# Two attentions on two halves of TensorE's rows, in an attention sandwich on one core

## The chip, the core and the metric

The kernel runs on one NeuronCore of a Trainium2 chip. Its time is the device time of one execution in microseconds (us). It has five engines: TensorE (PE) for matmuls, VectorE (DVE), ScalarE (ACT), GpSimd (POOL) and SyncE (SP), which here issues every DMA. Matmuls read SBUF (128 partitions) and write PSUM; the rows of TensorE's array are the partitions of its two operands, so a matmul whose operands lie on partitions 64 to 113 uses rows 64 to 113. Engines run on their own and wait for each other through semaphores.

## What is computed

The reference, cut to what matters (16 batches of 256 tokens, 128 features, 16 heads of 8):

```python
def attn(x):                                  # "A"
    q, k, v = heads(x @ Wq.T), heads(x @ Wk.T), heads(x @ Wv.T)
    p = softmax(einsum('bqhd,bkhd->bhqk', q, k) / sqrt(128))
    return einsum('bhqk,bkhd->bqhd', p, v)
def ffn_block(x):
    n1 = ln(x) * g1 + b1
    w = softmax(mean(n1, 1) @ rw + rb)        # weights of the 2 inner attentions
    for m in (0, 1):                          # "B0" and "B1", with own weights and biases
        o[m] = mha_m(n1) @ wo[m] + bo[m]
    x = x + w[0] * o[0] + w[1] * o[1]
    # then: ln, a router over 8 experts, the 2 best experts (128-256-128, gelu), added up
x = x + layernorm(attn(layernorm(x)))
x = x + layernorm(ffn_block(layernorm(x)))
```

So each batch has three attentions: the outer one, A, and the two inner ones, B0 and B1. There are 48 of them, called instances here.

## The kernel before

**Instances and slots.** The instances run in the order A0, A1, A2, B0(0), B1(0), A3, B0(1), B1(1), A4 and so on. The kernel is a pipeline of slots. In a slot one instance is attended (its softmax is made), the next one has its row maxima found, and the last one's last quarter of probs times V is finished. SLOTS lists the three of the main loop: "B0" (attend B0, maxima of B1), "B1" (attend B1, maxima of the A three batches on), "A" (attend that A, maxima of the next B0). step(k) runs them for k = 0 to 12, ten of these in a hardware loop; START and TAIL are the slots ahead of it and behind it. In the tail "first B0" to "last B0" are five slots that attend one inner attention and find the maxima of another, B0 and B1 in turn, and "last B1" attends alone.

**Three bf16 parts.** Queries and keys are kept to fp32 accuracy as three bf16 parts. project makes them on PE, ACT copies them out of PSUM, split_step (on DVE or POOL) makes the parts, store_parts writes the parts to a scratch in DRAM, and stack_heads reads them back with six DMAs, stacked on 48 partitions of qs and ks (RUNS says which part lies where), so that one bf16 matmul gives the six products of parts that are needed. qs and ks have three buffers each, a ring over the instances.

**Scores twice.** scores (s) multiplies query stack by key stack, on partitions 0 to 125 (SHIFT is 126): the 48 of the stack and 78 rows that were cleared to zero once. DVE takes the maximum of each row (maxima, line 1060); make_shift turns maxima into two bf16 numbers each; PE transposes them (shift0 and shift1, for heads 0 to 7 and 8 to 15; line 657), ACT copies them (save_shift, line 859), and shift_rows sends them by DMA to partitions 126 and 127 of qs, where ks has ones. shifted_scores (e) then multiplies all 128 partitions, with keys and queries exchanged, which gives scores less their maximum, transposed; ACT takes exp of them (line 846), and probs_v multiplies with V, in four strips of 32 columns of the array (line 747).

**Order on PE.** For each head of a slot: shifted_scores of the attended instance (two matmuls of 256 columns), scores of the other (two as well), after each odd head one quarter-step of probs_v (eight fp32 passes), and then what TENSOR_WORK lists for that head: shift transposes, projections, values, transposes of outputs and norms (fp32, on all 128 rows). Scores and shifted scores each have two PSUM banks, so head h waits for the maximum, or the exp, of head h - 2.

**Order on SyncE.** All DMAs are issued by SP in program order. In each slot run_slot issues the second half of the shift rows of the attended instance, the first half of the shift rows of the next, a store_parts and a stack_heads; stack_heads waits until the ring's former user has been attended:

```python
wait(sp, parts_out[r], 16 * (turn3(kind, k, off) + 1))
wait(sp, e_ready, 16 * (i - 2))
```

**The start.** DVE clears the six stacks (line 1292) between the parts of the first three layernorms; SP and PE wait for these clears (semaphore zeroed). POOL fills constants meanwhile.

Of the kernel before, what the change touches and what calls it, by code (L numbers as in the profile page):

```python
# [36 lines left out]
U32 = mybir.dt.uint32  # L37
AX_X = mybir.AxisListType.X

NB, T, D = 16, 256, 128  # L40
# [9 lines left out]

VW, VSTEP, ODD = 32, 36, 16
HEAD_ORDER = [half + 2 * g + odd for half in (0, HALF) for odd in range(2) for g in range(4)]
SHIFT = 126

RUNS = ((0, 1), (1, 2), (3, 3))

# [70 lines left out]
def known(k):  # L127
    return isinstance(k, int)


def real(k, off):

    return not known(k) or 0 <= k + off < NB


def place(kind, k, off):

    if known(k):
        return PLACE[(kind, k + off)]
    return 3 * k + 3 * off + {"A": -4, "B0": 3, "B1": 4}[kind]  # L140


def ring3(kind, k, off):

    return PLACE[(kind, k + off)] % 3 if known(k) else {"A": 2, "B0": 0, "B1": 1}[kind]


def turn3(kind, k, off):

    return PLACE[(kind, k + off)] // 3 if known(k) else k + off + {"A": -2, "B0": 1, "B1": 1}[kind]  # L150
# [10 lines left out]
def wait(eng, sem, value):  # L161

    if not (known(value) and value <= 0):
        eng.wait_ge(sem, value)
# [23 lines left out]
def sandwich_kernel(nc, x, w_proj, w_out, cols, rows, ffn_rw, ffn_rb, fw1, fw2, out):  # L188
    ctx = ExitStack()
    with ctx:  # L190
# [3 lines left out]
        def sem(name):  # L194
            return ctx.enter_context(nc.semaphore(name))
# [74 lines left out]
        wp_a_in = sem("wp_a_in")  # L270
        x_in = [sem(f"x_in{i}") for i in range(3)]
        passed = {e: sem(f"passed_{e}") for e in ("dve", "pool", "sp")}
        zeroed = sem("zeroed")
        ones_in = sem("ones_in")
        pool_const = sem("pool_const")
        xn = sem("xn")
# [91 lines left out]
        def _(sp):  # L368
# [14 lines left out]

            def ones_rows(i):

                sp.dma_start(ks[i][SHIFT:SHIFT + 2, :, :], onerow[:, :].rearrange("p (h n) -> p h n", h=H)).then_inc(ones_in, 16)

            def shift_rows(k, kind, off, half):

                i = place(kind, k, off)  # L390
                wait(sp, shift_out, 2 * i + half + 1)
                sp.dma_start(qs[ring3(kind, k, off)][SHIFT:SHIFT + 2, half * HALF:(half + 1) * HALF, :],
                             shiftrow[:, half, :]).then_inc(shift_in[half], 16)

            def store_parts(k, kind, off):
# [6 lines left out]
            def stack_heads(k, kind, off):  # L402
                i, r = place(kind, k, off), ring3(kind, k, off)
                wait(sp, parts_out[r], 16 * (turn3(kind, k, off) + 1))
                alone(sp, passed["sp"])
                wait(sp, e_ready, 16 * (i - 2))
                for c, n in RUNS:
                    for dst, first in ((qs, 0), (ks, 6 - n)):
                        sp.dma_start(dst[r][KD * c:KD * (c + n), :, :],
                                     scratch[r, first:first + n].rearrange("c d h n -> (c d) h n")).then_inc(stacked[r], 16)  # L410

            def step(k):
# [29 lines left out]

            for b in range(2):
                store_parts(0, "A", b)
                sp.wait_ge(zeroed, 2 * b + 2)
                stack_heads(0, "A", b)
            sp.wait_ge(onerow_set, 1)
            sp.wait_ge(zeroed, 6)
            for i in range(3):
                ones_rows(i)  # L450
            shift_rows(0, "A", 0, 0)
# [168 lines left out]
        def _(pe):  # L620
# [89 lines left out]
                            last = pe.matmul(o[:, e], ct[e][:, q * 128:(q + 1) * 128], wo[:, e, :], start=False, stop=(e == NM - 1))  # L710
                    last.then_inc(mix_ps, 1)

            def scores(k, kind, off, h):
                i, r = place(kind, k, off), ring3(kind, k, off)
                if h == 0:
                    pe.wait_ge(stacked[r], 96 * (turn3(kind, k, off) + 1))
                wait(pe, s_max, 16 * i + h - 1)
                for q in range(QT):
                    last = pe.matmul(s_ps[h % 2][:, q * T:(q + 1) * T], qs[r][0:SHIFT, h, q * 128:(q + 1) * 128],  # L719
                                     ks[r][0:SHIFT, h, :], start=True, stop=True)  # L720
                last.then_inc(s_ready, 1)

            def shifted_scores(k, kind, off, h):
                i, r = place(kind, k, off), ring3(kind, k, off)
                if h % HALF == 0:
                    pe.wait_ge(shift_in[h // HALF], 16 * (i + 1))
                wait(pe, e_done, 16 * i + h - 1)
                for q in range(QT):
                    last = pe.matmul(e_ps[h % 2][:, q * T:(q + 1) * T], ks[r][:, h, q * 128:(q + 1) * 128],  # L729
                                     qs[r][:, h, :], start=True, stop=True)  # L730
                last.then_inc(e_ready, 1)

            def probs_v(k, kind, off, quad, q):

# [23 lines left out]

            def run_slot(k, name, attend, maxima, last):
                for h in heads_of(attend, maxima, last):  # L760
                    if attend and real(k, attend[1]):
                        shifted_scores(k, *attend, h)
                    if maxima and real(k, maxima[1]):
                        scores(k, *maxima, h)
                    if h in (1, 3) and last and real(k, last[1]):
                        probs_v(k, *last, 3, h // 2)
                    if h % 2 and h >= 5 and attend and real(k, attend[1]):
                        probs_v(k, *attend, (h - 5) // 4, (h - 5) // 2 % 2)
                    for when, stage, kind, off, bank in TENSOR_WORK[name]:
                        if when == h and real(k, off):  # L770
                            work(k, stage, kind, off, bank)

            for slot in START:
                if slot[0] == "turn to B":
                    pe.wait_ge(row3_in, 16 * 3)
                if slot[0] == "maxima A0":
                    pe.wait_ge(zeroed, 6)
                if slot[0] == "attend A0":
                    pe.wait_ge(ones_in, 16 * 3)
                    pe.wait_ge(const_in, 16 * 7)  # L780
                run_slot(0, *slot)
            run_steps(pe, step)
# [271 lines left out]
        def _(dve):  # L1054
# [73 lines left out]
            def norm_x(k, off, part):  # L1128
                b = k + off
                if part == 0:  # L1130
                    if known(k):
                        dve.wait_ge(x_in[(b > 0) + (b > 2)], 16)
                    stats(xn, NX * b, 0, tile_at(xs, b), "x")
                elif part == 1:
                    aggregate(xn, NX * b, 2, "x")
                else:
                    wait(dve, xt_ps, b)
                    scale_to(xn, b, "x", tile_of(u0), tile_at(xs, b))
# [149 lines left out]
                            what(k, *args)  # L1288


            def clear(stack):
                dve.memset(stack[:, :, :].bitcast(U32), 0).then_inc(zeroed, 1)

            for b in range(3):
                if b == 0:
                    clear(qs[b])
                norm_x(0, b, 0)
                norm_x(0, b, 1)
                if b > 0:
                    clear(qs[b])  # L1300
                norm_x(0, b, 2)
                if b == 1:
                    for n in range(3):
                        split_parts(0, "A", 0, n)
                clear(ks[b])
            for slot in START:
                if slot[0] == "attend A1":
                    dve.wait_ge(const_in, 16 * 7)
# [106 lines left out]
```

## Time and profile before

| | |
|---|---|
| median of 3 runs | 944.78 us (943.86 to 945.4) |
| profiled execution | 943.48 us |
| its span in the trace | 941.5 us |
| mean granted clock of TensorE | 0.986 |
| PE busy | 854.9 us (91%) |
| DVE busy | 721.6 us (77%) |
| ACT busy | 633.5 us (67%) |
| POOL busy | 263.9 us (28%) |

The span is what the trace covers; the profiled execution took 2 us more than that. Busy time is the union of an engine's instructions. PE's instructions are pipelined, and their durations overlap, so that the distance from one start to the next says more than a duration. Rows of the trace give the start in us, the duration, the engine, the line of the kernel, and out<-in by the names of the tiles; x2 stands for two instructions merged; in brackets stands the idle time before, and what ended it. PEld are weight loads. SPq rows are DMA issues.

### The profile page before, as it was taken

Reading aid. Unit: us, or ns where it says so; the run is one execution under the profiler, and the core shown is the slowest. Engines: PE = TensorE matmul, PEld = TensorE weight load, DVE = VectorE, ACT = ScalarE, POOL = GpSimd, SP = SyncE. Lnnn points to the kernel's source line nnn. Section 1 sums busy time; section 2 is a strip of 40 time slices with the busy share of each in tenths; the row PEclk is TensorE's granted clock in tenths of the full one; section 3 lists DMA queues with packets and bytes.
Section 4 is the critical chain, followed back from the end, with each engine's and each line's share of the span. In section 5 each row is a group of like instructions: output and inputs, shape, how many; then the busy total and the mean of one; then the engine's idle time right before and its main releaser. Section 6 shows DMA issues by size and latency. Waiting matters only on the chain.

```text
span 941.5 us, 25099 instructions
## 1 busy us (share of the span) xinstructions
PE 854.9 (91%) x7652; PEld 506.5 (54%) x7652; DVE 721.6 (77%) x1865; ACT 633.5 (67%) x1384; POOL 263.9 (28%) x412
## 2 busy tenths in 40 slices
PE   3687599999999999999999999999999997878995
PEld 2343255555555556555556555555555553534885
DVE  7684688878888878888887878787978785753666
ACT  2167277777778777777777777777777765647652
POOL 5102423232324232323233333323222122100233
PEclk9999799999999999999999999999999999989999
DMA  5423543534253433434343342534344223220011
GB/s 151 89 36 110 110 76 74 81 69 83 53 90 62 86 66 78 75 68 83 69 73 79 68 85 51 92 58 77 63 83 73 53 53 68 51 36 3 12 39 40
DMA packets 56533, 65.17 MB, mean 69 GB/s; under 512 B 5723, under 2 KB 50396, under 8 KB 51868
## 3 DMA queue, kind: packets, MB, share of 16 engines
q1 hardware_dynamic: 56482, 64.52, 36.2%
q8 instruction: 28, 0.46, 0.2%
q14 instruction: 23, 0.19, 0.1%
HBM read 42.69 MB, written 20.97 MB: 68 GB/s over the span
## 4 chain that ended last, share of the span: by engine, by line
PE 67%; DMA 14%; DVE 6%; issue 6%; ACT 3%; POOL 2%; DVEq 1%; SPq 1%; POOLq 0%; ACTq 0%
PE e_ps L729 18%; PE o_ps L747 18%; PE s_ps L719 15%; DMA qs<-shiftrow 10%; PE miscX L645 3%; PE miscY L670 3%; DMA ks<-part_scratch 3%; PE miscX L710 2%; DVE rowmax L1060 2%; PE miscY L657 2%; PE miscY L676 2%; PE miscX L701 1%; ACT probs L846 1%; DMA part_scratch<-parts 1%; PE o_ps L803 1%
## 5 line engine op out<-in xcount | busy, mean ns | idle before, releaser
L1060 DVE TENSOR_REDUCE rowmax<-s_ps 128x2 f32<-128x512 f32 x768 | 515.0, 685 | 155.9 <-PE s_ps L719 149.9
L846 ACT ACTIVATE probs<-e_ps 128x512 f32<-128x512 f32 x768 | 445.2, 597 | 193.6 <-PE e_ps L729 188.5
L719 PE MATMUL s_ps<-ks,qs 126*128 126x256 bf16 x1536 | 301.2, 278 | 31.8 <-DMA ks<-part_scratch 23.8
L729 PE MATMUL e_ps<-qs,ks 128*128 128x256 bf16 x1536 | 298.6, 276 | 15.2 <-DMA qs<-shiftrow 10.6
L747 PE MATMUL o_ps<-probs,vext 128*32 128x256 f32 x3072 | 246.1, 392 | 0.1
L729 PEld LDWEIGHTS e_ps<-qs,ks 128*128 128x128 bf16 x1536 | 118.4, 98 | 156.6 <-ACT probs L846 83.3
L719 PEld LDWEIGHTS s_ps<-ks,qs 126*128 126x128 bf16 x1536 | 148.7, 99 | 65.3 <-DVE rowmax L1060 20.8
L747 PEld LDWEIGHTS o_ps<-probs,vext 128*32 128x32 f32 x3072 | 60.6, 108 | 82.1 <-issue 77.1
L355 POOL TENSOR_TENSOR rest<-qk,parts 128x512 f32<-128x512 f32 x46 | 54.0, 1175 | 135.7 <-ACT parts L879 135.7
L363 POOL TENSOR_TENSOR parts<-rest,parts 128x512 bf16<-128x512 f32 x46 | 53.3, 1159 | 3.7
L531 POOL TENSOR_SCALAR var_epsa<-mva 128x2 f32<-128x2 f32 x16 | 3.5, 220 | 152.2 <-DVE mva L1111 152.2
L852 ACT ACTIVATE heads_out<-o_ps 128x256 f32<-128x256 f32 x96 | 36.3, 378 | 12.9 <-PE o_ps L747 12.9
L645 PE MATMUL miscX<-ident,heads_out 128*128 128x128 f32 x192 | 37.9, 278 | 3.0 <-ACT heads_out L852 1.0
L859 ACT ACTIVATE shiftrow<-miscY 16x256 bf16<-16x256 bf16 x96 | 34.8, 362 | 7.0 <-PE miscY L657 6.5
L670 PE MATMUL miscY<-n1t,wp 128*128 128x256 f32 x128 | 33.9, 388 | 1.3 <-ACT n1t L912 1.3
L803 PE MATMUL o_ps<-probs 128*128 128x128 f32 x256 | 31.9, 278 | 1.6 <-issue 1.1
L531 POOL TENSOR_SCALAR var_epsz<-mvz 128x2 f32<-128x2 f32 x16 | 3.5, 218 | 106.7 <-DVE mvz L1111 106.7
L803 PEld LDWEIGHTS o_ps<-probs 128*128 128x128 f32 x256 | 30.3, 192 | 4.5 <-DVE mvf L1111 2.9
L1084 DVE RECIPROCAL inv<-miscX 128x16 f32<-128x16 f32 x96 | 23.7, 247 | 10.7 <-PE miscX L645 10.7
L657 PE MATMUL miscY<-identb,shift 128*16 128x128 bf16 x192 | 26.9, 222 | 5.3 <-DVE shift L1076 2.6
L645 PEld LDWEIGHTS miscX<-ident,heads_out 128*128 128x128 f32 x192 | 23.7, 140 | 14.6 <-issue 8.7
L879 ACT ACTIVATE parts<-qk 128x512 bf16<-128x512 f32 x48 | 30.7, 640 | 0.3
(127 smaller groups left out, 860.3 us busy)
## 6 DMA issues: line engine op xcount, KB each, us to landing
part_scratch<-parts SPq DMA_DIRECT2D x48, 384.0 KB, 2.6
qs<-part_scratch SPq DMA_DIRECT2D x48, 192.0 KB
ks<-part_scratch SPq DMA_DIRECT2D x48, 192.0 KB
qs<-part_scratch SPq DMA_DIRECT2D x48, 128.0 KB
ks<-part_scratch SPq DMA_DIRECT2D x48, 128.0 KB
qs<-part_scratch SPq DMA_DIRECT2D x48, 64.0 KB
ks<-part_scratch SPq DMA_DIRECT2D x48, 64.0 KB
out<-result SPq DMA_DIRECT2D x16, 128.0 KB, 1.8
```

The lines of the kernel that those rows point to most:

```text
L355: eng.tensor_tensor(both(rest), both(qk), part(r, 0), ALU.subtract).then_inc(split, 1)
L363: eng.tensor_tensor(part(r, 2), both(rest), part(r, 1), ALU.subtract).then_inc(split, 1)
L645: last = pe.transpose(dst[:, q * 128:(q + 1) * 128], src[:, q * 128:(q + 1) * 128], ident[:, :])
L657: last = pe.transpose(ps[0:2 * HALF, q * 128:(q + 1) * 128], shift[:, half, q, :], identb[:, :])
L670: last = pe.matmul(ps[:, j * T:(j + 1) * T], wp[:, 3 * (m + 1) + j, :], (nta if kind == "A" else n1t)[:, :], start=True, stop=True)
L719: last = pe.matmul(s_ps[h % 2][:, q * T:(q + 1) * T], qs[r][0:SHIFT, h, q * 128:(q + 1) * 128], ks[r][0:SHIFT, h, :], start=True, stop=True)
L729: last = pe.matmul(e_ps[h % 2][:, q * T:(q + 1) * T], ks[r][:, h, q * 128:(q + 1) * 128], qs[r][:, h, :], start=True, stop=True)
L747: last = pe.matmul(o[VW * g:VW * (g + 1), 0:T], vext[r][:, tile:tile + VW], probs[:, h, q * T:(q + 1) * T], start=(odd == 0 and q == 0), s ...
L803: last = pe.matmul(o_ps[par][:, q * 128:(q + 1) * 128], hidden[par][:, e, c * T + q * 128:c * T + (q + 1) * 128], w2s[par][:, e, c * D:(c ...
L846: act.activation(probs[:, h, :], e_ps[h % 2][:, :], ACT.Exp).then_inc(e_done, 1)
L852: act.activation(heads_out[:, half, :], o_ps[half][:, 0:T], ACT.Copy).then_inc(o_saved, 1)
L1060: dve.tensor_reduce(rowmax[:, h // HALF, :, h % HALF:h % HALF + 1], s_ps[h % 2][:, :].rearrange("p (q n) -> p q n", q=QT), AX_X, ALU.max). ...
```

## The change

B1, and the instance A1, are stacked on partitions 64 to 111, with their shift rows and ones on 112 and 113; all others on 0 to 47, with shift rows and ones on 48 and 49. Scores are contracted over 48 rows and shifted scores over 50, in place of 126 and 128. Each of the two is issued one matmul at a time: e, s, e, s in place of e, e, s, s. The cleared rows are no longer read, so the clears and their semaphore go. The ones are sent twice to each ks, at both places.

```diff
-SHIFT = 126
+STACK = 48
+HALF_ROWS = 64
+def row_base(kind, k, off):
+    return HALF_ROWS if kind == "B1" or (kind == "A" and known(k) and k + off == 1) else 0
...
             def ones_rows(i):
-                sp.dma_start(ks[i][SHIFT:SHIFT + 2, :, :], onerow[:, :].rearrange("p (h n) -> p h n", h=H)).then_inc(ones_in, 16)
+                for base in (0, HALF_ROWS):
+                    sp.dma_start(ks[i][base + STACK:base + STACK + 2, :, :],
+                                 onerow[:, :].rearrange("p (h n) -> p h n", h=H)).then_inc(ones_in, 16)
...
-                sp.dma_start(qs[ring3(kind, k, off)][SHIFT:SHIFT + 2, half * HALF:(half + 1) * HALF, :],
+                top = row_base(kind, k, off) + STACK
+                sp.dma_start(qs[ring3(kind, k, off)][top:top + 2, half * HALF:(half + 1) * HALF, :],
                              shiftrow[:, half, :]).then_inc(shift_in[half], 16)
...
-                        sp.dma_start(dst[r][KD * c:KD * (c + n), :, :],
+                        sp.dma_start(dst[r][base + KD * c:base + KD * (c + n), :, :],
                                      scratch[r, first:first + n].rearrange("c d h n -> (c d) h n")).then_inc(stacked[r], 16)
...
-                sp.wait_ge(zeroed, 2 * b + 2)
                 stack_heads(0, "A", b)
             sp.wait_ge(onerow_set, 1)
-            sp.wait_ge(zeroed, 6)
...
+            def scores(k, kind, off, h, q):
+                i, r, base = place(kind, k, off), ring3(kind, k, off), row_base(kind, k, off)
+                if q == 0:
+                    if h == 0:
+                        pe.wait_ge(stacked[r], 96 * (turn3(kind, k, off) + 1))
+                    wait(pe, s_max, 16 * i + h - 1)
+                last = pe.matmul(s_ps[h % 2][:, q * T:(q + 1) * T], qs[r][base:base + STACK, h, q * 128:(q + 1) * 128],
+                                 ks[r][base:base + STACK, h, :], start=True, stop=True)
+                if q == QT - 1:
+                    last.then_inc(s_ready, 1)
+            def shifted_scores(k, kind, off, h, q):
...
+                    wait(pe, e_done, 16 * i + h - 1)
+                last = pe.matmul(e_ps[h % 2][:, q * T:(q + 1) * T], ks[r][base:base + STACK + 2, h, q * 128:(q + 1) * 128],
+                                 qs[r][base:base + STACK + 2, h, :], start=True, stop=True)
...
                 for h in heads_of(attend, maxima, last):
-                    if attend and real(k, attend[1]):
-                        shifted_scores(k, *attend, h)
-                    if maxima and real(k, maxima[1]):
-                        scores(k, *maxima, h)
+                    for q in range(QT):
+                        if attend and real(k, attend[1]):
+                            shifted_scores(k, *attend, h, q)
+                        if maxima and real(k, maxima[1]):
+                            scores(k, *maxima, h, q)
...
-            def clear(stack):
-                dve.memset(stack[:, :, :].bitcast(U32), 0).then_inc(zeroed, 1)
```

## Rows read from the trace of the kernel before

**Rows 1.** The page's part 1: busy us, share, instructions.
```profile
PE 854.9 (91%) x7652; PEld 506.5 (54%) x7652; DVE 721.6 (77%) x1865; ACT 633.5 (67%) x1384; POOL 263.9 (28%) x412
```

**Rows 2.** Windows of slots B0, B1, A: length, busy by engine, clock, DMA.
```profile
core 0: us, PE busy (x) PEld busy (x) DVE busy (x) ACT busy (x) POOL busy (x), PEclk, DMA share, GB/s
359.61:375.29 15.68, 15.55 (x157) 9.33 (x153) 13.67 (x38) 11.42 (x24) 4.41 (x6) 1.00 0.43 76
375.29:391.13 15.84, 15.80 (x153) 8.98 (x150) 13.62 (x38) 12.24 (x27) 5.15 (x9) 1.00 0.42 76
391.13:408.32 17.19, 16.66 (x156) 9.97 (x154) 12.94 (x31) 13.51 (x32) 5.36 (x10) 1.00 0.38 70
```

**Rows 3.** Timeline of PE: head 8 of four slots, head 0 at 408.32.
```profile
368.31 0.39 PE L729 MATMUL e_ps<-qs,ks 128*128 128x256 bf16 x2
...
383.59 0.39 PE L729 MATMUL e_ps<-qs,ks 128*128 128x256 bf16 x2
...
400.23 0.39 PE L729 MATMUL e_ps<-qs,ks 128*128 128x256 bf16 x2 [0.53 <-DMA qs<-shiftrow]
...
408.32 0.39 PE L729 MATMUL e_ps<-qs,ks 128*128 128x256 bf16 x2
...
416.94 0.39 PE L729 MATMUL e_ps<-qs,ks 128*128 128x256 bf16 x2
```

**Rows 4.** Timeline of SyncE's issues: first stacking copies of three slots, a store.
```profile
374.59 0.28 SPq L409 DMA_DIRECT2D qs<-part_scratch  x1
...
388.56 0.40 SPq L400 DMA_DIRECT2D part_scratch<-parts  x1
391.30 0.27 SPq L409 DMA_DIRECT2D qs<-part_scratch  x1
...
407.63 0.28 SPq L409 DMA_DIRECT2D qs<-part_scratch  x1
```

**Rows 5.** Chain that ended last: shift rows of slot A, issue to landing.
```profile
394.99 5.19 DMA qs<-shiftrow
```

**Rows 6.** Timeline of PE: the third score pair, probs times V, the next pair.
```profile
408.99 0.38 PE L719 MATMUL s_ps<-ks,qs 126*128 126x256 bf16 x2
409.30 0.64 PE L747 MATMUL o_ps<-probs,vext 128*32 128x256 f32 x8
409.87 0.39 PE L729 MATMUL e_ps<-qs,ks 128*128 128x256 bf16 x2
```

**Rows 7.** Timeline of PE: a projection and what follows; the bias matmul.
```profile
406.13 1.03 PE L670 MATMUL miscY<-n1t,wp 128*128 128x256 f32 x4
407.00 0.38 PE L645 MATMUL miscX<-ident,heads_out 128*128 128x128 f32 x2
...
410.76 0.28 PE L708 MATMUL miscX<-row,ones 3*128 3x256 bf16 x1
410.97 0.71 PE L710 MATMUL miscX<-wo,ct 128*128 128x128 f32 x4
```

**Rows 8.** Timeline of PE's weight loads, 409 to 410.
```profile
408.99 0.10 PEld L719 LDWEIGHTS s_ps<-ks,qs 126*128 126x128 bf16 x1
409.30 0.16 PEld L747 LDWEIGHTS o_ps<-probs,vext 128*32 128x32 f32 x8 [0.21 <-issue]
```

**Rows 9.** Timeline of DVE in slot B0: maxima of heads 8, 12 and 13.
```profile
368.96 0.69 DVE L1060 TENSOR_REDUCE rowmax<-s_ps 128x2 f32<-128x512 f32 x1
...
372.61 1.29 DVE L1060 TENSOR_REDUCE rowmax<-s_ps 128x2 f32<-128x512 f32 x2 [0.21 <-PE s_ps L719]
```

**Rows 10.** Timeline of the start: two clears, POOL's fill, copies of ones.
```profile
8.59 1.76 DVE L1292 MEMSET ks<- 128x2048 uint32 x1 [0.37 <-issue]
...
11.46 1.76 DVE L1292 MEMSET qs<- 128x2048 uint32 x1 [0.38 <-issue]
...
12.27 3.50 POOL L585 MEMSET onerow<- 2x4096 bf16 x1
...
32.39 1.96 SPq L386 DMA_DIRECT2D ks<-onerow  x3
```

**Rows 11.** Chain that ended last: the last stacking copy in the tail.
```profile
784.21 6.82 DMA ks<-part_scratch
```

More of the change, by code:

```diff
@@ L272, in sandwich_kernel @@
         passed = {e: sem(f"passed_{e}") for e in ("dve", "pool", "sp")}
-        zeroed = sem("zeroed")
         ones_in = sem("ones_in")
@@ L406, in stack_heads @@
                 wait(sp, e_ready, 16 * (i - 2))
+                base = row_base(kind, k, off)
                 for c, n in RUNS:
                     for dst, first in ((qs, 0), (ks, 6 - n)):
-                        sp.dma_start(dst[r][KD * c:KD * (c + n), :, :],
+                        sp.dma_start(dst[r][base + KD * c:base + KD * (c + n), :, :],
                                      scratch[r, first:first + n].rearrange("c d h n -> (c d) h n")).then_inc(stacked[r], 16)
@@ L711, in work @@
                     last.then_inc(mix_ps, 1)
[L713 to L731, printed above, removed]
+            def scores(k, kind, off, h, q):
[8 more added lines that the diff above has]
+                    last.then_inc(s_ready, 1)
@@ new lines, in shifted_scores @@
+            def shifted_scores(k, kind, off, h, q):
+                i, r, base = place(kind, k, off), ring3(kind, k, off), row_base(kind, k, off)
+                if q == 0:
+                    if h % HALF == 0:
+                        pe.wait_ge(shift_in[h // HALF], 16 * (i + 1))
+                    wait(pe, e_done, 16 * i + h - 1)
+                last = pe.matmul(e_ps[h % 2][:, q * T:(q + 1) * T], ks[r][base:base + STACK + 2, h, q * 128:(q + 1) * 128],
+                                 qs[r][base:base + STACK + 2, h, :], start=True, stop=True)
+                if q == QT - 1:
+                    last.then_inc(e_ready, 1)
@@ L775, in _ @@
                     pe.wait_ge(row3_in, 16 * 3)
-                if slot[0] == "maxima A0":
-                    pe.wait_ge(zeroed, 6)
                 if slot[0] == "attend A0":
-                    pe.wait_ge(ones_in, 16 * 3)
+                    pe.wait_ge(ones_in, 16 * 6)
                     pe.wait_ge(const_in, 16 * 7)
@@ L1288, in run_slot @@
                             what(k, *args)
-            def clear(stack):
-                dve.memset(stack[:, :, :].bitcast(U32), 0).then_inc(zeroed, 1)
             for b in range(3):
[L1295 to L1301, printed above, removed]
+                for part in range(3):
+                    norm_x(0, b, part)
                 if b == 1:
@@ L1304, in _ @@
                         split_parts(0, "A", 0, n)
-                clear(ks[b])
             for slot in START:
```

## The prediction

> **What bounds the kernel now.** I read the page first, for the share of each engine: TensorE (PE) is busy 91% of the span [rows 1]. That share is no bound by itself, so I cut one period of the main loop into its three slots with the view of windows: PE is busy 15.55 of 15.68 us in slot B0, 15.80 of 15.84 in B1, 16.66 of 17.19 in A, at a granted clock of 1.00 (the 2.4 GHz level), with VectorE (DVE) at 13.67, 13.62 and 12.94 [rows 2]. So PE sets the pace inside a slot, but DVE stands 2 us behind it, and PE waits now and then.
>
> The timeline of PE shows where. I measure from head 8 of one slot to head 8 of the next, because at head 8 PE needs the second half of the shift rows: 368.31 (B0) to 383.59 (B1) is 15.28 us, to 400.23 (A) 16.64, to 416.94 (next B0) 16.71, together 48.63 [rows 3]. The row of 400.23 carries an idle of 0.53 us released by the DMA of the shift rows. SyncE's queue and the chain say why: the six copies that stack the next instance start at 391.30, and the shift rows, issued behind them at 394.99, land 5.19 us later, at 400.18, which is 8.88 after the first copy [rows 4, 5]. For B1 the copies start at 374.59, and head 8 runs at 383.59, 9.00 later. So a second bound lies just under PE: first copy plus 8.9 us gives head 8, however fast PE is. The first copy in turn waits for the last shifted scores of the slot before (B0 to B1, A to B0), or, in B1, for the store at 388.56 that itself stands behind the first half of the shift rows [rows 4].
>
> **What pairing gives on PE.** Shifted scores (e) and scores (s) of one head are four matmuls of 256 columns. From e at 408.32 to the next head's s at 408.99 lie three pairs, 0.67, so 0.22 a pair and 0.11 a matmul [rows 3, 6]. If the halves 0-49 and 64-113 run side by side, a head costs 0.22 in place of 0.44, and 16 heads save 3.5 us a slot. That holds in B0 (attend rows 0, maxima rows 64) and B1 (64 and 0), not in A, where instance A and instance B0 both lie at row 0.
>
> No row of before shows two row halves at once. The nearest is column strips: eight fp32 matmuls of 256 columns in probs times V take 0.57 from 409.30 to 409.87 [rows 6], while four of them on the whole array take 0.87 from 406.13 to 407.00 [rows 7], so eight would take 1.74. Strips do overlap, and their eight weight loads lie within 0.16 us [rows 8]. Bounds for a pair: 0.11 (full overlap) and 0.22 (none). I take 0.11, because the strips come to 0.57 against a floor of 0.44 plus the change of mode priced next. The Trainium skill, TensorEngine Tiling, section Key Properties, says that different tiles can load weights and multiply in parallel; by that the pair is 0.11 as well, and no run here shows it for row halves yet.
>
> **What mode changes cost.** From s at 408.99 to probs times V at 409.30 it is 0.31, where pair to pair is 0.22: 0.09 for going from 128 columns to 32 [rows 6]. The 3-row bias matmul starts at 410.76 and the 128-row one at 410.97, 0.21 for 256 bf16 columns that otherwise cost 0.11: 0.10 for a change of row mode [rows 7]. I take 0.095. Before, scores and the fp32 work (transposes, projections, values) share the 128-row mode; now each border between them is a change. Counted off TENSOR_WORK, a piece after an even head adds two, a piece after probs times V, after the shift transposes or after another piece adds one: B0 5 before head 8 and 4 after, B1 5 and 3, A 4 and 5, so 26 a period, 2.5 us. Bounds: 0, and 0.31 as for the whole step into probs times V.
>
> Against this stands a rule. First the row: a load of s's weights starts at 408.99, together with the s matmuls that run 0.38 from 408.99, both over 126 rows [rows 6, 8]; a load hides behind a matmul in the same rows. The Trainium skill, TensorE: Matmul & The Clock Gate, section What overlaps and what doesn't, says that a load overlaps a running matmul only where the row group differs; the trace disagrees. By the row, slot A keeps its 0.44 a head.
>
> **Sum for one period.** *B0 to B1.* After head 8 DVE decides: its maximum of head 8 starts at 368.96, that of head 13 ends at 372.61 + 1.29 = 373.90, with 0.21 idle between [rows 9], 4.73 us of work. With e and s side by side that of head 8 starts 0.43 after e (now 0.65, less 0.22). The last head's scores wait for the maximum of head 13, at 5.16, and now shifted scores wait with them, because they are interleaved; 0.41 later (as now) the copies start, at 5.57 after head 8 where it was 374.59 - 368.31 = 6.28. Gain 0.71. PE alone would get there at 6.28 - 7 x 0.22 + 4 x 0.095 = 5.1. Behind the new wait stand the exp of ScalarE and probs times V, which run later by as much but set no end here. B1's first half takes 8.30 now, all but covered by the 8.9, so nothing more is won there. *B1 to A.* The store stands behind the shift rows made after head 10: three heads save 0.66, one change of mode costs 0.1, so at most 0.55; ScalarE's order (an exp and the second norm ahead of the shift rows) can keep it at 0. I take 0.35. *A to B0.* Five changes cost 0.48, and the last head's e is ready 0.11 later, as its four matmuls alternate in the same rows. The copies start at 407.63 - 400.23 = 7.40 after head 8, now 7.99; plus 8.88 is 16.87 against 16.71: a loss of 0.1 to 0.2. PE alone would be there at 16.71 - 1.76 + 10 x 0.095 = 15.9: what B0 saves before head 8 meets the copies, which now land last. So 0.71 + 0.35 - 0.1 = 0.96, say 1.0 us a period. The three slots run for k = 0 to 12, 13 periods: 13 us. Bounds: 0 a period, if the waits hold everything, and 2.0, if DVE's and the copies' gates give way by 0.3 a slot.
>
> **The ends.** *Clears.* Six memsets of 1.76 us leave DVE. The one at 8.59 stands ahead of the statistics of the second batch and so ahead of the first store; the one at 11.46 runs beside POOL's fill of onerow (12.27, 3.50), behind which DVE's next step would wait anyway [rows 10]. I take 1.7, bounds 0 and 3.5; the other four lie beside the first store and copies. Three more copies of ones go to SyncE at some 0.65 each (1.96 for three [rows 10]), ahead of the first shift rows; I take 0, as those wait for scores that start later still, and 2.0 if they don't. *A0 and A1 of the start*: DVE bound, 0.8. *Tail*, five paired slots (first B0 to last B0): two begin with PE waiting out a copy (6.82 us at 784.21 [rows 11]) whose issue follows PE through the slot before; 0.75 each for these, 1 to 2 for the three slots that PE paces, less the changes in the last slot: 5, bounds 0 and 11.
>
> Sum: 13 + 1.7 + 0.8 + 5 = 20.5. The profiled execution took 943.48 (span 941.5), 1.3 below the median of 944.78; so about 924 as a median. A change under 0.2% (1.9 us) can't be told from none here. Likeliest case's own range: 908 to 936.
>
> **Rivals.**
> *1. The halves run one after another* (slower). Then only the 26 changes are left. B0 to B1 loses 0.73 (0.38 after head 8, and B1's first half at 8.65 passes the copies), B1 to A 0.2, A to B0 0.96: 1.9 a period, 25 us, with 2 to 3 in the tail, less the clears: 970. For it: no row shows row halves at once. Against it: the column strips. It decides from a pair above 0.18: the 64 pairs of a period then save under 0.04 each, less than the 2.5 us of changes. Chance 0.14.
> *2. All is hidden.* PE saves, but the copies and DVE's order hold every head 8 where it is; only the clears and the start show: 940. For it: head 8 of B1 and A sits on the landing already. Against: the copies start after the last head, which PE itself sets in B0. Chance 0.13.
> *3. More is won.* DVE isn't as tight after head 8 as I read it (part of its 1.29 for two maxima may be waiting), and the period falls by 2 to 3, the tail by 10: 895 to 905. Chance 0.08.
> *4. Loads are no longer hidden in the same rows*, by the rule named above. In slot A 64 loads of 0.1 would stand open, 6.4 us a slot, 83 in all: 1005. The load at 408.99 speaks against it. Chance 0.01.
>
> Forecast 0.64. Faster by over 0.2%: 0.64 + 0.08 + most of rival 2 = 0.80; within 0.2%: 0.05; slower: 0.15. For 8 in 10 the range is 903 to 946: it leaves out rivals 1 and 4 and the far end of rival 3.
>
> **What would show it.** In B0 and B1 the rows of e and s start in pairs 0.11 apart in place of 0.22; in A they alternate at 0.11 a matmul, as now. The step from s to a transpose grows from 0.22 to 0.31. Waits of PE on the shift rows at head 8 grow in B1 and A and appear in B0; waits of s on DVE's maxima appear after head 8. The first store comes 1.7 us earlier. What makes it wrong: pairs at 0.22; changes of mode dearer than 0.1; a granted clock under 1.00 in the loop while PE waits; a landing of the copies that is not 8.9 after the first.

## The result and the profile after

The changed kernel takes 979.81 us (median of 6 runs, 964.08 to 995.79) where the kernel before, timed with it on the same chip, takes 945.09 (942.64 to 951.72). The ratio is 1.0244 [1.0166, 1.0322]: ratios with their 95% intervals, here and below, leave out runs over 1.5% above the fastest of their kernel, here the three slowest of the six, while the two medians stand as 1.037 to one. The forecast was 924. The wide scatter of the changed kernel's own runs belongs to the result: their mean granted clock goes from 0.896 to 0.928, and the time follows it. The profiled execution is the slowest of the six, 995.79 with a span of 993.7; what is read below are its places and durations, not its total.

The page first, parts 1 and 2 (the clock in 40 slices of the span, in tenths of 2.4 GHz):

```profile
PE 898.6 (90%) x7652; PEld 421.2 (42%) x7652; DVE 712.9 (72%) x1859; ACT 637.6 (64%) x1384; POOL 263.5 (27%) x412
...
PEclk9995599999999999769999989999958677877999
```

Against [rows 1] PE is busy 44 us longer although the halves were to save it work, and the clock row dips in the middle of the loop. Next the windows: the start, the loop from its first slot to the tail's first, and the rest.

```profile
core 0: us, PE busy (x), PEclk, DMA share, GB/s
0.00:121.57 121.57, 94.08 (x486) 0.81 0.43 94
121.57:793.57 672.00, 636.56 (x5886) 0.93 0.39 69
793.57:993.70 200.13, 167.94 (x1286) 0.83 0.17 36
```

The same three stretches of the kernel before last 115.90, 635.47 and 190.13 us at clocks of 0.94, 1.00 and 0.96. So 5.7 us are lost in the start, 36.5 in the loop and 10.0 behind it, 52.2 in all, which is the difference of the two spans. What a loop slot costs at either level stands in windows of single slots: B0, B1, A at 2.4 GHz, then an A and a B0 through which the clock falls (columns as in [rows 2]):

```profile
476.72:491.85 15.13, 14.35 (x157) 6.23 (x154) 13.34 (x38) 11.01 (x24) 4.30 (x6) 1.00 0.44 79
491.85:507.38 15.53, 14.24 (x153) 6.07 (x149) 14.28 (x38) 12.39 (x28) 5.48 (x10) 1.00 0.43 77
507.38:525.50 18.12, 17.96 (x155) 9.53 (x154) 13.13 (x30) 13.73 (x32) 5.08 (x8) 1.00 0.36 66
397.67:421.78 24.11, 23.09 (x155) 11.09 (x155) 13.99 (x32) 14.88 (x33) 5.06 (x8) 0.75 0.28 52
421.78:442.88 21.10, 21.10 (x157) 8.46 (x153) 12.94 (x33) 10.46 (x22) 4.08 (x6) 0.56 0.31 54
```

Two findings. At 2.4 GHz the period is 15.13 + 15.53 + 18.12 = 48.78, against 48.71 in [rows 2]: B0 and B1 are shorter, A is longer by as much. And one fall costs 24.11 + 21.10 - 18.12 - 15.13 = 12.0 us. Thirteen periods of 48.78 are 634, so the other 38 of the loop's 672 us are the low clock. That is so in the profiled execution; the run of 964.08 is 19 us over the kernel before in all. So two things need a cause: why the clock falls, and why nothing is won where it doesn't.

The timeline of PE, for the pairs (B0 at 525.50, A at 507.38), for changes of mode (520.88 to 521.45), and for head 8 of B1, A and the next B0:

```profile
500.22 0.28 PE L737 MATMUL e_ps<-qs,ks 50*128 50x256 bf16 x1 [0.34 <-DMA qs<-shiftrow]
...
507.38 0.28 PE L737 MATMUL e_ps<-qs,ks 50*128 50x256 bf16 x1
507.49 0.27 PE L726 MATMUL s_ps<-ks,qs 48*128 48x256 bf16 x1
...
516.42 0.28 PE L737 MATMUL e_ps<-qs,ks 50*128 50x256 bf16 x1
...
520.88 0.27 PE L726 MATMUL s_ps<-ks,qs 48*128 48x256 bf16 x1
521.08 0.44 PE L708 MATMUL miscX<-ident,context 128*128 128x128 f32 x2
521.45 0.28 PE L737 MATMUL e_ps<-qs,ks 50*128 50x256 bf16 x1
...
525.50 0.28 PE L737 MATMUL e_ps<-qs,ks 50*128 50x256 bf16 x1
525.51 0.28 PE L726 MATMUL s_ps<-ks,qs 48*128 48x256 bf16 x1
525.62 0.27 PE L737 MATMUL e_ps<-qs,ks 50*128 50x256 bf16 x1
525.63 0.27 PE L726 MATMUL s_ps<-ks,qs 48*128 48x256 bf16 x1
...
534.33 0.28 PE L737 MATMUL e_ps<-qs,ks 50*128 50x256 bf16 x1 [0.50 <-DMA qs<-shiftrow]
```

In B0 e and s start 0.01 apart and the next pair 0.12 later: the halves run side by side. In A they alternate at 0.11. SyncE's issues show what the waits hang on:

```profile
491.37 0.29 SPq L418 DMA_DIRECT2D qs<-part_scratch  x1
...
494.84 9.87 SPq L400 DMA_DIRECT2D qs<-shiftrow  x2
...
524.92 0.27 SPq L418 DMA_DIRECT2D qs<-part_scratch  x1
```

The shift rows for B1's head 8 are issued at 494.84, the first of the two of that row, and the head starts at 500.22, 5.4 us later; the six stacking copies begin at 491.37, 8.85 before the head. As in [rows 4, 5], the shift rows stand behind the stacking copies.

### The profile page after: what moved, and what is told of

The parts are those of the page before. It is cut to its first block, busy times and chain, and to the rows that moved or that the text cites. A ratio compares the mean times of both kernels' runs of the same rounds, so it can differ in the third digit from the quotient of the medians.

```text
span 993.7 us, 25094 instructions
## 1 busy us (share of the span) xinstructions
PE 898.6 (90%) x7652; PEld 421.2 (42%) x7652; DVE 712.9 (72%) x1859; ACT 637.6 (64%) x1384; POOL 263.5 (27%) x412
## 4 chain that ended last, share of the span: by engine, by line
PE 50%; DMA 18%; DVE 10%; issue 10%; ACT 5%; POOL 2%; DVEq 1%; SPq 1%; ACTq 1%; POOLq 0%
DMA qs<-shiftrow 15%; PE e_ps L737 15%; PE o_ps L756 12%; PE s_ps L726 8%; DVE rowmax L1068 5%; PE miscY L677 3%; PE miscX L652 3%; DMA ks<-part_scratch 3%; PE miscX L717 2%; ACT probs L854 2%; PE miscY L683 2%; PE miscY L664 1%; PE miscX L708 1%; ACT shiftrow L867 1%; PE o_ps L811 1%
## 5 line engine op out<-in xcount | busy, mean ns | idle before, releaser
L737 PE MATMUL e_ps<-qs,ks 50*128 50x256 bf16 x1536 | 343.1, 297 | 26.8 <-DMA qs<-shiftrow 13.8
L726 PE MATMUL s_ps<-ks,qs 48*128 48x256 bf16 x1536 | 339.7, 298 | 27.4 <-DMA ks<-part_scratch 17.1
L756 PE MATMUL o_ps<-probs,vext 128*32 128x256 f32 x3072 | 275.4, 435 | 0.0
L737 PEld LDWEIGHTS e_ps<-qs,ks 50*128 50x128 bf16 x1536 | 121.6, 97 | 236.3 <-ACT probs L854 106.7
L726 PEld LDWEIGHTS s_ps<-ks,qs 48*128 48x128 bf16 x1536 | 111.0, 98 | 62.4 <-DVE rowmax L1068 32.9
L756 PEld LDWEIGHTS o_ps<-probs,vext 128*32 128x32 f32 x3072 | 63.6, 113 | 95.1 <-issue 90.2
L652 PE MATMUL miscX<-ident,heads_out 128*128 128x128 f32 x192 | 44.2, 315 | 5.2 <-ACT heads_out L860 1.7
L677 PE MATMUL miscY<-n1t,wp 128*128 128x256 f32 x128 | 42.6, 463 | 0.9 <-ACT n1t L920 0.9
L365 POOL CAST parts<-rest 128x512 bf16<-128x512 f32 x46 | 28.1, 611 | 9.6 <-POOL rest L360 9.6
```

What stands on the lines that cost most here:

```text
L652: last = pe.transpose(dst[:, q * 128:(q + 1) * 128], src[:, q * 128:(q + 1) * 128], ident[:, :])
L677: last = pe.matmul(ps[:, j * T:(j + 1) * T], wp[:, 3 * (m + 1) + j, :], (nta if kind == "A" else n1t)[:, :], start=True, stop=True)
L726: last = pe.matmul(s_ps[h % 2][:, q * T:(q + 1) * T], qs[r][base:base + STACK, h, q * 128:(q + 1) * 128], ks[r][base:base + STACK, h, :], ...
L737: last = pe.matmul(e_ps[h % 2][:, q * T:(q + 1) * T], ks[r][base:base + STACK + 2, h, q * 128:(q + 1) * 128], qs[r][base:base + STACK + 2, ...
L756: last = pe.matmul(o[VW * g:VW * (g + 1), 0:T], vext[r][:, tile:tile + VW], probs[:, h, q * T:(q + 1) * T], start=(odd == 0 and q == 0), s ...
```

## The experiments

Two theories of the clock came first. **R**: it falls because scores drive 48 or 50 rows of the array in place of 126 or 128. **I**: it falls because paired slots end early and PE idles at the copies. The kernel before, timed beside each of the kernels below, took 944.7 to 945.5 us, and 952.65 beside the last; ratios are to it.

**Half height everywhere, no halves** (e1_rows): all instances at row 0, order e, e, s, s.

```diff
-    return HALF_ROWS if kind == "B1" or (kind == "A" and known(k) and k + off == 1) else 0
+    return 0
```

> Everything at row 0, order e, e, s, s as in the kernel before, 48 and 50 rows, no clears: the fewer rows and the changes of row mode alone, with no pairing. Theory R (the granted clock falls because the score matmuls use 48 to 50 rows in place of 126 to 128): the clock falls here as well, mean under 0.96, and the time is 970 or more. Theory I (it falls because PE stands idle where paired slots finish early and wait for copies): PE hardly idles here, the clock stays at 0.98 or more, and the time is 943 plus 26 changes of 0.1 a period less what the copies hide, 955 to 970.

It took 1095.13 us (1042 to 1115), far longer than expected of it. The windows of a period in the middle of the loop:

```profile
466.69:483.34 16.65, 16.65 (x156) 1.00 0.40 72
483.34:499.96 16.62, 16.58 (x153) 1.00 0.40 72
499.96:517.71 17.75, 17.75 (x156) 1.00 0.37 67
```

Here PE hardly waits (0.27 us at most ahead of a head 8) and stays at 2.4 GHz from 201 to 768 us, at 50 rows. Low rows alone do not make the clock fall. The fall at 767.9 comes in slot A, 2.6 us behind the first longer wait there, of 0.46 us for shift rows. From about 75 to 201 us (there matmuls of 256 columns start 0.2 apart; the trace has no granted clock for this stretch) and again for the 99 us from 768 on it stays low with PE all but never idle: once low it was slow to come back. So neither theory stands as it was put.

**Stacks padded to 62 and 64 rows** (e2_pad64), with the clears:

```diff
-STACK = 48
+STACK = 62
```

> The changed kernel with each half filled up: 62 rows for the scores and 64 for the shifted ones, the rows between cleared as in the kernel before; pairing, order and waits as in the changed kernel. Theory R: more rows, so the clock falls less, mean 0.95 or more, and the time is 940 to 955. Theory I: clock 0.89 to 0.93 and 964 to 996 as the changed kernel, plus up to 2 for the clears.

960.46, ratio 1.0138 [1.0095, 1.0180], between what the two theories gave it. The period is 49.26 in the middle, and the mean clock of the four runs is 0.943 to 0.954, above all six of the changed kernel (0.896 to 0.928); in the loop it is 0.99, where the profiled execution of the changed kernel had 0.93. The rows added hold only zeros, so what counts is that they are driven. More rows help, which favours R.

**The waits filled** (e4_fill): two fp32 matmuls over 128 rows ahead of head 8's wait in B1 and A, written to a bank that is overwritten.

```diff
+                    wait(pe, e_done, 16 * i + h - 1)
+                    if h == HALF and kind != "B0":
+                        for n in range(FILL):
+                            pe.matmul(e_ps[h % 2][:, 0:T], wp[:, n % 9, :], ...)
...
-                    wait(pe, e_done, 16 * i + h - 1)
```

> The changed kernel with two fp32 matmuls over 128 rows whose result is overwritten (0.87 us with two changes of mode of 0.1) put on PE ahead of the wait for the second half of the shift rows, in the slots that attend B1 and A. Theory I: with the wait filled the clock stays at 0.97 or more, and the time is 940 to 950. Theory R: the waits were not the cause; the clock stays under 0.95, and the time is 965 or more.

1016.98, ratio 1.0643 [1.0556, 1.0730], loop clock 0.90. This is where R put it, and yet it does not separate the theories: the filling is longer than the wait, so head 8 of A comes at 9.81 us in slot after slot, and PE then waits 0.42 us for VectorE's shift numbers at 12.4. The clock falls 13.2 to 14.8 us into eight of the thirteen. The filling moved the waits on rather than removing them.

**Every slot paired** (e6_alternate): the half is the parity of the instance's number.

```diff
+    n = PLACE[(kind, k + off)] if known(k) else 3 * ODD_STEP[0] + 3 * off + {"A": -4, "B0": 3, "B1": 4}[kind]
+    return HALF_ROWS * (n % 2)
```

> The half is chosen by the instance's number in the order of instances (even: rows 0, odd: rows 64), so that all slots pair, slot A too; the loop's body holds two steps. PE saves 3.5 us less 0.9 in slot A as well. If the clock held at 1.00: 910 to 925, as the copies' 8.9 us and VectorE's order would still bound each slot. Theory R: slot A's matmuls use as few rows as before, so the clock is no better than 0.93, time 950 to 985. Theory I: PE idles more in all three slots, so the clock is 0.90 or lower, 960 to 1000.

1033.5, ratio 1.0916 [1.0872, 1.0960], loop clock 0.87. This is longer than either theory gave it. PE waits 35.4 us for shift rows in the loop (13.8 in the changed kernel): the more is paired, the longer the waits, and the clock falls in every A slot. These A slots do pair (in one, e at 255.84 starts with s at 255.84), and in all but one the clock falls within 3.4 us behind a wait at head 8 of 0.84 to 3.15 us (at 265.1 in the slot just quoted, behind 2.15 us that end at 263.65). So pairs did not keep the clock there, while in this kernel's B1 slots waits of up to 1.5 us brought no fall. Why A and not B1 stays open.

**A probe of the clock** (e9_stream). It leaves out the kernel's computation and runs streams of matmuls alone:

> A probe that leaves out the whole computation (its output is the input copied): TensorE alone, bf16 matmuls of 256 columns on constant data. Five streams of 160 after a rest of 30 exponential-sized ScalarE instructions (about 20 us): full 128 rows; rows 0-49; rows 0-63; pairs of rows 0-49 and 64-113; pairs of rows 0-63 and 64-127. Then, each after 120 full-height matmuls, twelve times 16 (pairs: 32) of each kind with a rest of one ScalarE instruction (about 1 us) between. Last 160 of rows 0-49 right behind 120 full ones. Theory R: the full stream rises to 2.4 GHz within some us, rows 0-49 and 0-63 alone rise late or never, pairs lie between; with rests the full height holds the clock longest and the 50 rows lose it first; rows 0-49 right behind full ones fall. Theory I: all five rise alike and what falls in the second part is the same for all heights, since the rests are the same.

Windows of its parts, in the order of the expectation: five streams from rest, five series with rests, and 50 rows behind 128:

```profile
core 0: us, PE busy (x), PEclk, DMA share, GB/s
23.11:42.20 19.09, 19.09 (x160) 1.00 0.00 1
62.20:96.20 34.00, 33.97 (x160) 0.50 0.00 0
116.40:150.40 34.00, 33.97 (x160) 0.50 0.00 1
170.60:191.00 20.40, 20.37 (x320) 0.85 0.01 2
211.00:230.10 19.10, 19.04 (x320) 0.92 0.01 3
245.80:274.00 28.20, 20.94 (x176) 1.00 0.00 1
288.10:335.40 47.30, 39.37 (x193) 0.55 0.00 1
351.60:398.40 46.80, 38.87 (x193) 0.56 0.00 1
415.50:446.30 30.80, 22.80 (x385) 1.00 0.01 2
460.40:491.30 30.90, 22.90 (x386) 1.00 0.01 2
505.40:522.90 17.50, 17.50 (x161) 1.00 0.00 1
```

The first row is not of one clock: the trace has no grant before 26.4 us, and the 160 take 19.09 where 17.5 is the pace at 2.4 GHz. The full height rises early in its stream. Rows 0-49 and rows 0-63 keep PE busy for 33.97 of 34.00 us and stay at 1.2 GHz throughout. Pairs rise. With rests in which PE stands idle for 0.72 us between groups the full height and both kinds of pairs hold 2.4 GHz, and single halves lose it within the series and do not get it back. Without rests 50 rows hold the clock that 128 rows had raised. So in the probe it takes both: single half-height matmuls hold the clock, but not through rests, and in 34 us from 1.2 GHz it did not rise. This is R and I together, and without any change of mode. The Trainium skill, TensorE: Matmul & The Clock Gate, section What's actually happening, has the clock follow how busy PE has been lately. These rows disagree in so far as PE was busy throughout and the clock stayed at 1.2 GHz.

In the changed kernel this points at slot A, the only loop slot where half-height matmuls run alone, with waits among them; the falls at 409.8, 570.2, 720.4 and 778.4 us all begin in an A slot. Two rows of its trace, head 8 of two A slots:

```profile
308.89 0.28 PE L737 MATMUL e_ps<-qs,ks 50*128 50x256 bf16 x1 [0.46 <-DMA qs<-shiftrow]
...
566.31 0.28 PE L737 MATMUL e_ps<-qs,ks 50*128 50x256 bf16 x1 [0.52 <-DMA qs<-shiftrow]
```

The second is followed by the fall at 570.2, the first by none. In the four A slots in which the clock falls, head 8 waited 0.52, 0.64, 0.94 and 1.15 us; in the nine others it waited 0.46 or less.

**Full height where nothing can pair** (e7_wide_alone): halves swapped, so that in slot A both operands end at row 127; there e reads rows 0 to 127 and s rows 0 to 125, in the old order; paired slots keep 62 and 64 rows.

```diff
+                low = 0 if wide else base
-... qs[r][base:base + STACK, h, ...], ks[r][base:base + STACK, h, :] ...
+... qs[r][low:base + STACK, h, ...], ks[r][low:base + STACK, h, :] ...
```

> The changed kernel, except that the halves are swapped (second inner attention at rows 0-63, the others at rows 64-127), the stacks are cleared and padded to 62 and 64 rows, and where the two scores of a slot lie in the same half (slot A of the loop, which cannot pair) both read all 126 and 128 rows, in the order e, e, s, s of the kernel before. The output stays the reference's. Theory R (the clock falls because the scores drive fewer rows of the array): slot A runs at before's height, so the falls that begin in it go away; granted clock 0.97 or more in the loop, slot A 17.2 to 18.0 us without the changes of mode, B0 and B1 as in the changed kernel (15.1 and 15.5), 930 to 945 us. Theory I (the clock falls because paired slots end early and wait for their copies): the paired slots wait as before, clock 0.95, 955 to 965 us as with 62 and 64 rows everywhere.

944.43 us, ratio 0.9991 [0.9944, 1.0037]. Its loop, and its wait for shift rows there:

```profile
116.69:745.78 629.09, 586.02 (x5885) 1.00 0.41 74
```

```profile
PE e_ps L742 <- DMA qs<-shiftrow: 17.8, 30, 1.6
```

The longest of these waits stands in a slot A:

```profile
737.69 0.39 PE L742 MATMUL e_ps<-qs,ks 128*128 128x256 bf16 x2 [1.55 <-DMA qs<-shiftrow]
```

No fall is left in the loop, though the waits are, up to 1.55 us: theory R is borne out for slot A. Slot A has also lost its changes of mode, and the whole loss against the kernel before is gone. But PE, busy 586 us where it was 622, wins only 6 us of loop: it waits for shift rows (17.8 us in 30 waits, the longest 1.6). Pairing's saving turns into that wait.

**The order alone** (e8_before_turns): the kernel before, with e, s, e, s at 126 and 128 rows.

```diff
-                    shifted_scores(k, *attend, h)
-                    scores(k, *maxima, h)
+                    for q in range(QT):
+                        shifted_scores(k, *attend, h, q)
+                        scores(k, *maxima, h, q)
```

> The kernel before with nothing but the order changed: e, s, e, s within a head in place of e, e, s, s, at 126 and 128 rows. Both theories: the loads of weights stay hidden and no pair forms, so heads stay at 0.45 us, the clock stays at 0.98, 945 us within 2 us. If the order alone delayed the exponentials or the maxima (the first of the two is ready 0.11 us later), at most 0.11 us a slot: 950 us.

952.87, ratio 1.0086 [1.0061, 1.0112]: dearer than expected. The median period is 49.18 (48.71 before).

**Halves without interleaving** (e5_halves_eess): the changed kernel in the order e, e, s, s.

```diff
                     for q in range(QT):
                         if attend and real(k, attend[1]):
                             shifted_scores(k, *attend, h, q)
+                    for q in range(QT):
                         if maxima and real(k, maxima[1]):
                             scores(k, *maxima, h, q)
```

> The changed kernel with halves and rows as changed, but in the order e, e, s, s. A pair can form only where an e stands next to an s: the second e with the first s, and the last s of one head with nothing before the next head. Heads of B0 and B1 then cost 0.34 us in place of 0.23 (a third of the pairing is left). Theory R: rows per time are lower than before and higher than with full pairing, clock 0.93 to 0.97; with the period some 1 us longer than the changed kernel's, 965 to 1000 us. Theory I: less waiting than with full pairing, clock 0.97 or more and 955 to 965 us.

962.00, ratio 1.0202 [1.0151, 1.0252]; period 48.74. The expected loss of pairing didn't come. PE's timeline in slot B0:

```profile
507.04 0.28 PE L737 MATMUL e_ps<-qs,ks 50*128 50x256 bf16 x1
507.05 0.28 PE L726 MATMUL s_ps<-ks,qs 48*128 48x256 bf16 x1
507.16 0.27 PE L737 MATMUL e_ps<-qs,ks 50*128 50x256 bf16 x1
507.16 0.27 PE L726 MATMUL s_ps<-ks,qs 48*128 48x256 bf16 x1
```

The first s, queued behind both e, starts beside the first e. Interleaving is not what makes the pair.

**The stacking copies behind the shift rows** (e10 on the kernel before, e11 on the changed one, e12 on e7). In the loop a stack_heads is held back until the next slot's second shift rows are issued; its data are needed two slots after its store.

```diff
                 if attend and real(k, attend[1]):
                     shift_rows(k, *attend, 1)
+                held = HELD.get(name)
+                if held and real(k, held[1]):
+                    stack_heads(k, *held)
...
                     if real(k, bring[1]):
                         store_parts(k, *bring)
-                        stack_heads(k, *bring)
```

> The kernel before, with one change of order in the loop's SyncE queue: the six stack copies of a slot (0.77 MB, needed only two slots later) are issued behind the next slot's copy of the second shift rows instead of ahead of it. Theory C (head 8 of a slot waits because the copy of the shift rows lands behind the six stack copies that were issued ahead of it: 5.7 us from issue to landing, with the last stack copy landing 0.1 us earlier): the copy lands some 2 to 3 us after its issue, slot A loses its wait of 0.5 us (10.6 us in all on that wait in the profile), period 48.0 to 48.2, 935 to 942 us. Rival (the copies take their time by themselves, or the stack copies are late in their new place): 943 to 950 us or slower.

> The changed kernel with the same change of order in the queue. Theory C: the waits at head 8 go away, the period at 2.4 GHz falls from 48.78 towards TensorE's own 46.55 us, and as slot A has fewer waits the falls of the clock become fewer too: 930 to 965 us. If the clock falls on rows alone, whatever the waits, it stays near 0.90 and the time near 965 to 985 us. Rival to C: 975 to 1000 us, as the changed kernel.

> The kernel with swapped halves, 62 and 64 rows where slots pair and 126 and 128 rows where they do not, with the same change of order in the queue. Theory C: no falls of the clock in the loop (as without it), period from 48.75 to between TensorE's own 45.45 and 47 us, 905 to 930 us: faster than both kernels. Rival to C: 940 to 948 us, as without the change of order.

927.61, ratio 0.9812 [0.9785, 0.9839]; 942.99, ratio 0.9975 [0.9949, 1.0001]; 914.33, ratio 0.9663 [0.9637, 0.9689]. The first gained more than either theory gave it, the other two came out inside theory C. The windows of a loop period, B0, B1, A, of e10:

```profile
448.09:463.69 15.60, 15.55 (x156) 9.25 (x152) 13.67 (x38) 11.38 (x24) 4.42 (x6) 1.00 0.43 77
463.69:479.38 15.69, 15.65 (x153) 8.98 (x149) 13.57 (x38) 12.16 (x27) 5.17 (x9) 1.00 0.42 76
479.38:495.87 16.49, 16.49 (x157) 9.98 (x154) 13.27 (x31) 13.52 (x32) 5.36 (x10) 1.00 0.39 73
```

of e11:

```profile
460.83:475.61 14.78, 14.41 (x156) 6.14 (x153) 13.16 (x37) 10.99 (x24) 4.17 (x6) 1.00 0.44 81
475.61:491.03 15.42, 14.53 (x152) 6.09 (x149) 14.46 (x40) 12.41 (x28) 5.61 (x10) 1.00 0.42 78
491.03:508.95 17.92, 17.89 (x157) 9.54 (x156) 13.02 (x30) 13.73 (x32) 5.05 (x8) 1.00 0.37 67
```

and of e12, with its wait for shift rows in the loop:

```profile
442.23:457.12 14.89, 14.47 (x157) 6.09 (x153) 13.29 (x37) 11.20 (x24) 4.18 (x6) 1.00 0.45 80
457.12:472.44 15.32, 14.42 (x152) 6.15 (x149) 14.39 (x40) 12.41 (x28) 5.60 (x10) 1.00 0.42 78
472.44:488.93 16.49, 16.49 (x156) 9.97 (x154) 13.02 (x31) 13.51 (x32) 5.10 (x9) 1.00 0.40 73
```

```profile
PE e_ps L748 <- DMA qs<-shiftrow: 0.6, 1, 0.6
```

The periods are 47.78, 48.12 and 46.70. In e12 the wait of 17.8 us is 0.6; head 8 of A comes 8.41 after the slot's start and came at 9.33 and 9.62 in two of e7's. So the shift rows were late because the stacking copies stood ahead of them. In e11 slot A still runs at 50 rows but has no waits to speak of, and the clock stays up in the loop from its second slot to the last (0.99 over the loop): the other half of the clock's cause, seen in the kernel itself. Ahead of the loop and behind it the clock is still low (0.75 and 0.87). With copies out of the way, halves are worth 47.78 - 46.70 = 1.08 us a period, 14 us over thirteen, and 927.61 - 914.33 = 13.3 was measured.

**e12 without interleaving** (e13_wide_late_eess): the order e, e, s, s everywhere.

```diff
-                        side, q = (n // QT, n % QT) if wide else (n % 2, n // 2)
+                        side, q = n // QT, n % QT
```

> The fastest kernel so far (swapped halves, full height where slots do not pair, stack copies behind the shift copy; 914 us) with the order e, e, s, s in all slots, so without the interleaving. With halves and this order the changed kernel already paired e with s in the profile (507.04 and 507.05 us, 507.16 and 507.16), and in the kernel before the interleaving alone cost 0.5 us a period. If the pair forms whatever the order: heads stay at 0.23 us, B0 and B1 within 0.2 us of 14.89 and 15.33, slot A unchanged at 16.49, 908 to 915 us. If the interleaving is what keeps the pairs full: heads at 0.34 us, periods 2 to 3 us longer, 940 us or more.

915.90, 0.9 over what was expected if the pairs form, ratio 0.9620 [0.9589, 0.9652] to a kernel before at 952.65; period 46.63 where e12 has 46.70. The two intervals overlap: with pairs the order made no difference that could be told. Either is faster than both kernels of this case.

## Why the prediction was wrong

The step that failed is one that the sum did not have: TensorE's clock. "A granted clock under 1.00 in the loop while PE waits" stood among what would make it wrong, with no price, no chance and no rival, and the range ended at 946. It cost the profiled execution some 38 us in the loop alone; the six runs lie at 964 to 996, and e7, where full height in slot A takes the falls away there, gives 944. Without that, a second step was wrong too, on the waits: at 2.4 GHz the period was 48.78 and not 47.6. By the prediction's own steps:

- **Bound.** That a landing of copies stands just under PE was read rightly [rows 4, 5]. That first copy plus 8.9 us is a fixed bound was not asked further: e10 shows that it is an order in SyncE's queue, worth 17.7 us to the kernel before with no other change.
- **Pairs at 0.11.** Right: 0.12 measured, a head 0.23 in place of 0.45.
- **Changes of mode, 2.5 us a period.** 521.08 to 521.45 is 0.37, and 520.88 to 521.08 is 0.20, so 0.15 and 0.09 more than the 0.22 and 0.11 without a change, where 0.095 was priced. In sum they are dearer: e1 and e10 both run without waits or pairs in their loops and differ in height; 51.02 - 47.78 = 3.2 us for the 26 counted, 0.12 each.
- **B0 to B1, 14.57.** Measured 485.21 to 500.22, 15.01. The copies start 6.16 after head 8 and not 5.57, and land 8.85 later, as assumed. In e11, where nothing waits for copies, B0 gains 15.60 - 14.78 = 0.8 where 3.5 of PE time are saved less about 1.05 for mode (16.65 against 15.60 in e1 and e10): the rest I read as waits for maxima and exps, DVE being busy 13.2 and 14.5 us of B0 and B1; no run tested that.
- **B1 to A, 16.3.** Measured 16.20: right.
- **A to B0, 16.87.** Measured 516.42 to 534.33, 17.91: the largest miss of the period. A's second half takes 525.50 - 516.42 = 9.08, where it was 8.09 [rows 3], more than five changes at 0.095 (some 0.2 of it goes with the interleaving: without it, in e5, A slots last 17.95 in place of 18.14); and the landing is 9.41 after the first copy at 524.92. So the period is 15.01 + 16.20 + 17.91 = 49.12 there, not 47.6.
- **Ends.** Clears: A0's first e at 42.27 in place of 43.64, 1.4 for 1.7. The tail was to win 5 and loses with the clock.
- **The rules on loads and tiles.** In A e and s alternate in the same rows at 0.11, so the loads stay hidden. The trace disagrees again with what the Trainium skill says in TensorE: Matmul & The Clock Gate, section What overlaps and what doesn't, of loads in the same row group. In B0 e and s start at 525.50 and 525.51. The trace agrees with the Trainium skill, TensorEngine Tiling, section Key Properties, that two tiles can multiply at once.

Of the rivals, the slower one named the wrong mechanism (pairs run side by side), and "all is hidden" (940) is what the loop of e7 shows, where the clock stays up: 944, by that rival's mechanism, the copies taking what pairing saves. What stays open: why with 62 and 64 rows (e2) one wait of 0.53 us in slot A brought a fall and others of 0.56 and 0.84 none, why in e4 the clock fell in eight A slots and not in four with the same waits, and why in e6 it fell though slot A paired.

## What to carry to other kernels

Packing two short matmuls into row halves cuts PE's time, but a slot where only one half is used drives less of the array for as long, and if it also waits, the clock can fall and stay low; keep what can't pair at full height, even with rows of zeros, and do not count on pairs to keep the clock through longer waits (e6). When a saving on the bound engine brings no time, look for the wait that took its place and for what stands ahead of the awaited transfer in its queue; here one reorder of issues was worth more than the whole packing. Price the clock as a term of its own wherever a change makes matmuls smaller.

## What the runs showed of the hardware

- A full stream of single matmuls over 50 or 64 rows stayed at 1.2 GHz for 34.00 us with PE busy 33.97, while 128 rows and pairs of halves rose in theirs; behind 128 rows the same 50 rows kept 2.4 GHz for 17.5 us.
- Rows of zeros count as height: with 62 and 64 rows in place of 48 and 50 the mean clock of the runs was 0.943 to 0.954 in place of 0.896 to 0.928.
- In slot A of the changed kernel the clock fell in the four slots where head 8 waited 0.52 to 1.15 us and in none of the nine where it waited 0.46 or less; at full height (e7) it stayed up through waits of up to 1.55.
- TensorE started an s queued behind two e beside the first of them (507.04 and 507.05), so the pair needs no interleaving; without halves interleaving alone cost 0.86%.
